# LayerNorm's inverse root as a power on GpSimd, and GpSimd's constants after the first statistics, in a two-layer cross-attention decoder

### What does this kernel compute?

```python
def _ln(x, g, b):
    m = jnp.mean(x, axis=-1, keepdims=True)
    v = jnp.var(x, axis=-1, keepdims=True)
    return (x - m) / jnp.sqrt(v + EPS) * g + b

h = _ln(x, ln1_g, ln1_b)
q = (h @ sa_wq + sa_bq).reshape(Bx, Lx, H, HD) * scale
k = (h @ sa_wk + sa_bk).reshape(Bx, Lx, H, HD)
v = (h @ sa_wv + sa_bv).reshape(Bx, Lx, H, HD)
q = _apply_rope(q, cos[:Lx], sin[:Lx])
k = _apply_rope(k, cos[:Lx], sin[:Lx])
a = _attn(q, k, v, causal=True).reshape(Bx, Lx, E)
x = x + (a @ sa_wo + sa_bo)
h = _ln(x, ln2_g, ln2_b)
...
x = x + (a @ ca_wo + ca_bo)
h = _ln(x, ln3_g, ln3_b)
return x + (jax.nn.gelu(h @ fc1_w + fc1_b) @ fc2_w + fc2_b)
```

### Which lines change?

The inverse root `(variance + eps) ** -0.5` of each of the five norms is computed by a `pow` on GpSimd, from a sum that VectorE writes, and VectorE refines it by the same Newton step as before. ScalarE's square roots, VectorE's reciprocals and the four loads of the square-root table (with the load of the exponential's table behind the second norm) are gone. GpSimd's constants, in another order among themselves, are set when GpSimd comes to the step `("tr", "ln1", 3)` of the list. In the list that step stands behind `stats` of both halves of the first norm and behind `k[0]`, which ends with `("first", ("k", 0))`; `half` of `("k", 0)` comes after it.

```diff
--- before.py
+++ after.py
@@ -174,20 +174,20 @@
     k = [[("proj", "k", c, f) for f in range(KT)] + [("first", ("k", c))] for c in range(NCH)]
     q = {a: [("proj", a, 0, f) for f in range(KT)] + [("first", (a, 0))] for a in ("sa", "ca", "la")}
     cx = [[("ctxk", l, f) for f in range(KT)] + [("first", ("ctxk", l))] for l in range(2)]
-    keys = ([("table", ACT.Sqrt, 0), ("stats", "ln1", 0), ("warm", WARM_START), ("tr", "ln1", 0), ("tr", "ln1", 1),
+    keys = ([("stats", "ln1", 0), ("warm", WARM_START), ("tr", "ln1", 0), ("tr", "ln1", 1),
              ("stats", "ln1", 1)] + k[0] + [("tr", "ln1", 2), ("tr", "ln1", 3)]
             + second(("k", 0)) + q["sa"] + second(("sa", 0)) + k[1]
             + [("v", 0)] + second(("k", 1)) + [("v", 1), ("v", 2), ("v", 3), ("table", ACT.Exp, 0)])
     out = keys + attention("sa", SA_LAG, [[("load", n)] for n in SA_LOADS],
                            [[t] for t in cx[0] + second(("ctxk", 0))] + [[("load", n)] for n in TAIL_LOADS])
-    out += [("table", ACT.Sqrt, 1), ("tr", "oT_sa", 0), ("wo", "sa"), ("stats", "ln2", 0), ("table", ACT.Exp, 1)]
+    out += [("tr", "oT_sa", 0), ("wo", "sa"), ("stats", "ln2", 0)]
     out += [("ctxv", 0), ("tr", "ln2", 0)] + q["ca"]
     out += second(("ca", 0)) + attention("ca", CROSS_LAG)
-    out += [("table", ACT.Sqrt, 2), ("tr", "oT_ca", 0), ("wo", "ca"), ("stats", "ln3", 0), ("table", ACT.Gelu_apprx_tanh, 0)]
+    out += [("tr", "oT_ca", 0), ("wo", "ca"), ("stats", "ln3", 0), ("table", ACT.Gelu_apprx_tanh, 0)]
     out += cx[1][:-1] + [("ctxv", 1), ("tr", "ln3", 0)] + [("load", n) for n in MLP_LOADS]
     out += mlp(0)[:6] + cx[1][-1:] + second(("ctxk", 1)) + [("load", "up1")] + mlp(0)[6:] + [("table", ACT.Exp, 2)]
     out += [("tr", "x3", 0)] + q["la"] + second(("la", 0)) + attention("la", CROSS_LAG)
-    out += [("table", ACT.Sqrt, 3), ("addatt",), ("stats", "ln4", 0), ("table", ACT.Gelu, 0), ("tr", "ln4", 0)]
+    out += [("addatt",), ("stats", "ln4", 0), ("table", ACT.Gelu, 0), ("tr", "ln4", 0)]
     out += [("lnout",)] + mlp(1) + [("store",)]
     seen = {}
     for i, s in enumerate(out):
@@ -272,8 +272,9 @@
         swap = sb("swap", [P, KT, CH])
         part = sb("part", [P, 2, 3, KT * CH], BF16)
         scratch = sb("scratch", [P, 2 * SCRATCH_WARM])
-        std = sb("std", [P, len(norms), CH // P])
-        eps = sb("eps", [P, 1])
+        base = sb("variance_and_eps", [P, len(norms), CH // P])
+        root = sb("inverse_root", [P, len(norms), CH // P])
+        minus_half = sb("minus_half", [P, 1])
         st6 = sb("st6", [P, len(norms), CH // P, 6])
         mv = sb("mv", [P, len(norms), CH // P, 2])
         nw = sb("nw", [P, len(norms), 3, CH // P])
@@ -304,7 +305,8 @@
         s_pv, s_evac = sem("pv_done"), sem("o_evacuated")
         s_lnout = sem("ln4_written")
         s_hid = sem("hid_used")
-        s_mv, s_std, s_eps = sem("variances_ready"), sem("roots_ready"), sem("eps_set")
+        s_mv, s_std, s_half = sem("variances_ready"), sem("inverse_roots_ready"), sem("minus_half_set")
+        s_aggr = sem("variances_aggregated")
         s_shift = sem("scaled_means_ready")
         s_dve, s_pool = sem("dve_chain"), sem("pool_chain")
         block = ctx.enter_context(nc.Block())
@@ -680,7 +682,7 @@
                 dve.wait_ge(s_dve, chain[0])
 
             dve.memset(ones3[:, :], 1.0).then_inc(s_ones3, 1)
-            dve.memset(eps[:, :], EPS).then_inc(s_eps, 1)
+            dve.memset(minus_half[:, :], -0.5).then_inc(s_half, 1)
             dve.memset(ps_o[:, :, :], 0.0)
             for s in ORDER:
                 k = s[0]
@@ -759,17 +761,17 @@
                     link(ins)
                     for t in range(nt):
                         ins = dve.bn_aggr(mv[:, z, t, :], st6[:, z, t, :])
-                    ins.then_inc(s_mv, 1)
-                    dve.wait_ge(s_mv, z + 1)
-
+                    ins.then_inc(s_aggr, 1)
+                    dve.wait_ge(s_aggr, z + 1)
+
+                    dve.tensor_scalar(base[:, z, 0:nt], mv[:, z, 0:nt, 1], EPS, None, ALU.add).then_inc(s_mv, 1)
                     y, v = nw[:, z, 0, 0:nt], nw[:, z, 1, 0:nt]
                     dve.tensor_scalar(v, mv[:, z, 0:nt, 1], EPS, -0.5, ALU.add, ALU.mult)
                     dve.wait_ge(s_std, z + 1)
-                    link(dve.reciprocal(y, std[:, z, 0:nt]))
-                    w = nw[:, z, 2, 0:nt]
-                    link(dve.tensor_tensor(w, y, y, ALU.mult))
+                    w, y0 = nw[:, z, 2, 0:nt], root[:, z, 0:nt]
+                    link(dve.tensor_tensor(w, y0, y0, ALU.mult))
                     link(dve.tensor_tensor(w, w, v, ALU.mult))
-                    link(dve.scalar_tensor_tensor(y, w, 1.5, y, ALU.add, ALU.mult))
+                    link(dve.scalar_tensor_tensor(y, w, 1.5, y0, ALU.add, ALU.mult))
                     if s == LN_ACT:
                         dve.scalar_tensor_tensor(v, mv[:, z, 0:nt, 0], -1.0, y, ALU.mult, ALU.mult).then_inc(s_shift, 1)
                         continue
@@ -876,12 +878,10 @@
                 if k == "table":
 
                     if nth[s] == 0:
-                        act.wait_ge(s_eps, 1)
-                    act.activation(scratch[0:1, nth[s]:nth[s] + 1], eps[0:1, :], s[1])
+                        act.wait_ge(s_half, 1)
+                    act.activation(scratch[0:1, nth[s]:nth[s] + 1], minus_half[0:1, :], s[1])
                 if k == "stats":
                     z, nt = norms[s[1:]], tiles_of[s[1:]]
-                    act.wait_ge(s_mv, z + 1)
-                    act.activation(std[:, z, 0:nt], mv[:, z, 0:nt, 1], ACT.Sqrt, bias=eps[:, :]).then_inc(s_std, 1)
                     if s == LN_ACT:
 
                         act.wait_ge(s_shift, 1)
@@ -965,23 +965,28 @@
                 ins.then_inc(s_pool, 1)
                 pool.wait_ge(s_pool, chain[0])
 
-            pool.memset(bias3[:, :, :].rearrange("p a e -> p (a e)").bitcast(I32), 0).then_inc(s_bclear, 1)
-            pool.wait_ge(s_bclear, 1)
-            pool.memset(cT[:, :, LY:LYP], 0.0).then_inc(s_padded, 1)
-            pool.wait_ge(s_padded, 1)
-            pool.memset(V[:, :, :, HD:HD + 1], 1.0).then_inc(s_ones, 1)
-            pool.wait_ge(s_ones, 1)
-            pool.memset(KA[SROW:SROW + 2].rearrange("r h c f n -> r (h c f n)").bitcast(I32), TWO_ONES).then_inc(s_kones, 1)
-            pool.wait_ge(s_kones, 1)
-
-            pool.wait_ge(s_rows, 16)
-            for i in range(3):
-                pool.tensor_copy(bpart[:, i, :], brow[:, :]).then_inc(s_bpart, 1)
-                pool.wait_ge(s_bpart, i + 1)
-                if i < 2:
-                    link(pool.tensor_tensor(brow[:, :], brow[:, :], bpart[:, i, :], ALU.subtract))
+            def constants_of_start():
+                pool.memset(bias3[:, :, :].rearrange("p a e -> p (a e)").bitcast(I32), 0).then_inc(s_bclear, 1)
+                pool.wait_ge(s_bclear, 1)
+                pool.wait_ge(s_rows, 16)
+                for i in range(3):
+                    pool.tensor_copy(bpart[:, i, :], brow[:, :]).then_inc(s_bpart, 1)
+                    pool.wait_ge(s_bpart, i + 1)
+                    if i < 2:
+                        link(pool.tensor_tensor(brow[:, :], brow[:, :], bpart[:, i, :], ALU.subtract))
+                pool.memset(cT[:, :, LY:LYP], 0.0).then_inc(s_padded, 1)
+                pool.wait_ge(s_padded, 1)
+                pool.memset(V[:, :, :, HD:HD + 1], 1.0).then_inc(s_ones, 1)
+                pool.wait_ge(s_ones, 1)
+                pool.memset(KA[SROW:SROW + 2].rearrange("r h c f n -> r (h c f n)").bitcast(I32), TWO_ONES).then_inc(s_kones, 1)
+                pool.wait_ge(s_kones, 1)
+
+
             for s in ORDER:
                 k = s[0]
+                if s == ("tr", "ln1", 3):
+
+                    constants_of_start()
                 if s == ("place", ("sa", 0)):
 
                     pool.wait_ge(s_masks, 32)
@@ -1010,6 +1015,13 @@
                     pool.wait_ge(s_part[s[1]][1], 1)
                     pool.tensor_tensor(part_of(n, 2, w), rot_of(s[1])[:, :, :], part_of(n, 1, w),
                                        ALU.subtract).then_inc(s_part[s[1]][2], 1)
+                elif k == "stats":
+
+                    z, nt = norms[s[1:]], tiles_of[s[1:]]
+                    pool.wait_ge(s_half, 1)
+                    pool.wait_ge(s_mv, z + 1)
+                    pool.tensor_tensor(root[:, z, 0:nt], base[:, z, 0:nt], minus_half[:, 0:1].to_broadcast([P, nt]), ALU.pow).then_inc(s_std, 1)
+                    pool.wait_ge(s_std, z + 1)
                 elif k == "lnout":
 
                     pool.wait_ge(s_lnrow, 16)
```

### What did one profiled run look like?

How to read it: one execution, slowest core, us unless ns; L and a number is a source line. 1 busy time by engine, 2 the same in 40 slices (tenths; PEclk the granted TensorE clock), 3 DMA queues, 4 the chain that set the end, 5 groups by cost and what they waited for, 6 DMA issues and landing times.

```text
span 216.5 us, 3688 instructions; the slowest of 8 cores (213.4 to 216.5 us)
## 1 busy us (share of the span) xinstructions
PE 176.5 (82%) x1392; PEld 116.0 (54%) x1392; DVE 115.0 (53%) x300; ACT 77.7 (36%) x161; POOL 25.8 (12%) x29
## 2 busy tenths in 40 slices
PE   3767985887899989998696878797997688985993
PEld 1233554541345456566485633586876575454882
DVE  1777999989958987303392851161004286142001
ACT  2065023300235656771600056444351004756220
POOL 8910364000040000000000000001100000005000
PEclk9979999997559999999999699999999999999998
DMA  6970296750064300491004000005650500000001
GB/s 110 281 261 4 63 237 140 175 115 1 0 190 134 101 2 4 121 358 51 3 10 136 1 5 0 0 3 164 173 191 5 147 0 5 1 3 0 0 0 48
DMA packets 12281, 17.56 MB, mean 81 GB/s; under 512 B 1740, under 2 KB 7656, under 8 KB 12136
## 3 DMA queue, kind: packets, MB, share of 16 engines
q1 hardware_dynamic: 9416, 10.35, 18.1%
q10 hardware_dynamic: 2848, 6.97, 10.5%
HBM read 10.51 MB, written 0.26 MB: 50 GB/s over the span
## 4 chain that ended last, share of the span: by engine, by line
PE 52%; DVE 25%; issue 9%; DMA 7%; SPq 3%; ACT 2%; ACTq 0%; DVEq 0%
PE ps_o L638 10%; PE ps_work L653 7%; PE ps_exp L665 6%; PE ps_exp L602 6%; DVE swap L726 5%; PE ps_work L559 4%; PE ps_work L443 3%; PE ps_work L494 3%; SPq L393 3%; DMA KA<-part 2%; PE ps_work L645 2%; DMA xkey<-in_xk 2%; DVE rot L730 2%; DVE ps_work L792 2%; PE ps_work L474 2%
## 5 line engine op out<-in xcount | busy, mean ns | idle before, releaser
L941 ACT ACTIVATE probs<-ps_exp 128x512 f32<-128x512 f32 (+4 forms) x72 | 34.3, 501 | 71.6 <-PE ps_exp L610 48.9
L443 PE MATMUL ps_work<-ones 128*128 128x256 bf16 x274 | 37.4, 276 | 0.9 <-DVE mcol L792 0.8
L443 PEld LDWEIGHTS ps_work<-ones 128*128 128x128 bf16 x274 | 26.3, 99 | 6.7 <-DVE mcol L792 2.4
L792 DVE CUSTOM_DVE_ANT_0 ps_work<-ps_work,mask_wide 128x512 f32<-128x512 f32 x32 | 21.7, 708 | 3.0 <-PE ps_work L559 2.6
L559 PE MATMUL ps_work<-KA,Q_sa 96*128 96x512 bf16 x48 | 21.2, 450 | 1.1 <-DMA KA<-part 1.0
L653 PE MATMUL ps_work<-hT_ln,w_up 128*128 128x256 f32 x64 | 16.2, 381 | 2.4 <-issue 2.4
L811 DVE TENSOR_REDUCE mcol<-ps_work 128x2 f32<-128x308 f32 (+2 forms) x32 | 13.1, 463 | 9.5 <-PE ps_work L563 4.8
L844 DVE TENSOR_TENSOR x<-x,ps_exp 128x512 f32<-128x512 f32 x2 | 1.4, 686 | 31.6 <-PE ps_exp L665 31.6
L602 PE MATMUL ps_exp<-Q_sa,KA 98*128 98x256 bf16 (+7 forms) x128 | 17.0, 241 | 0.0
L665 PE MATMUL ps_exp<-w_down,hid 128*128 128x256 f32 x64 | 16.1, 379 | 0.0
L828 DVE RECIPROCAL rec<-ps_work 128x8 f32<-128x8 f32 x12 | 2.4, 204 | 23.6 <-PE ps_work L645 23.6
(11 more groups left out here) (130 smaller groups left out, 256.2 us busy)
## 6 DMA issues: line engine op xcount, KB each, us to landing
KA<-part SPq DMA_DIRECT2D x12, 256.0 KB, 4.2
Q_sa<-part SPq DMA_DIRECT2D x12, 128.0 KB, 2.8
w_up<-in_fc ACTq DMA_DIRECT2D x2, 512.0 KB, 7.2
w_down<-in_fc ACTq DMA_DIRECT2D x2, 512.0 KB, 9.9
w_down<-in_l1w ACTq DMA_DIRECT2D x2, 512.0 KB, 6.2
w_up<-in_l1w ACTq DMA_DIRECT2D x1, 1024.0 KB, 6.5
KC<-part SPq DMA_DIRECT2D x12, 80.0 KB, 6.6
Q_ca<-part SPq DMA_DIRECT2D x6, 128.0 KB, 2.4
```

The lines of the kernel that those rows point to most:

```text
L443: pe.matmul(dst[:, 0:HALF], ones3[:, :], ones3[:, :].unsqueeze(1).to_broadcast([P, HALF // P, P]), start=True, stop=True)
L792: ins = dve.tensor_tensor_reduce(src[:, :], src[:, :], mask_wide[:, :], 1.0, NEG, ALU.add, ALU.max, dst)
L941: act.activation(dst, src, ACT.Exp, scale=SCALE).then_inc(free(s), 1)
```

### What were the times without the change?

| | |
|---|---|
| device time, median of 2 runs | 218.25 us (217.95 to 218.55) |
| the profiled execution: its own time, its span | 218.34 us, 216.5 us |
| TensorE matmul / VectorE / ScalarE / GpSimd busy | 82% / 53% / 36% / 12% of the span |
| chain that ended last, by engine | TensorE 52%, VectorE 25%, issue 9%, DMA 7%, SyncE queue 3%, ScalarE 2% |
| ScalarE table loads (L880) | 9, of 1283 ns each |
| `KA<-part` transfers | 12 of 256 KB, median 4.2 us from issue to landing |

### Faster or slower?

Run time went up by 4.6%.

The changed kernel took 229.37 us (median of 11 runs), the kernel before 218.88 us on the same chips (median of 10). The ratio, taken from undisturbed runs alone, is 1.046, with a 95% interval of 1.041 to 1.051; on the 218.25 us of before that is 228.3 us.

The account below looks back on a forecast made before the run. The prediction took the chain through VectorE and the transfer of the keys' last part as the bound: 218.25 + 7.0 (block) - 0.8 (start) + 0.9 (power) - 0.3 (table load) = 225.05, rounded to 225.0 us; range 221.3 to 229.0 us.

Parts of the forecast that it names:

- the core of the prediction: First keys: constants land between GpSimd's first subtraction and third part, so VectorE takes the second keys at 44.5, not 37.50 us.
- other than forecast: Second keys: the chain was forecast to run through VectorE and then the transfer of the keys' last part.
- The term for the block: GpSimd's constants, 11.25 us long, end near 38 us and delay VectorE's first part of the second keys by 7.0 us.
- a gain at the start of 0.8 us: First norm: without GpSimd's memset holding VectorE's operation, it is ready about 0.8 us sooner, pulling everything behind it forward.
- the 4.2 assumed: First keys' third part: its transfer takes the median of 4.2 us and lands near 44.5 us.
- Nothing absorbs the delay: Behind the second keys: the chain moves along by 7.0 us; delayed bias rows hold only the value projections, which have room.
- the first load of a table was taken as hidden: ScalarE: the table loads that go were said to be mostly hidden; only one gives back 0.3 us or so.
- The later norms: Three later norms: the power replacing root and reciprocal adds about 0.3 us at each, 0.9 us in all.
- a table load that goes: Behind the second layer norm's root: the deleted load gives back 0.3 us or so.
- the 0.5 to 1 us assumed: Norms: VectorE sum and GpSimd power, whose cost no row showed, were put at 0.5 to 1 us.

### Why was the prediction right, and what it missed at the start?

**The main cause: where the constants stand.** The changed kernel is slower by a ratio of 1.046 because GpSimd sets its constants, a block of 11.35 us, between the first subtraction of the first keys and their third part. That was the core of the prediction, and it held. With the block moved to GpSimd's idle time from 15.0 us on and nothing else changed, the ratio fell to 1.012, so the place makes about 7.4 us of some 10. At the first matmul on the second half of the keys it is 5.9 us in the median of the cores (54.74 against 48.83 us). The other 1.5 us are less than the uncertainty of some 2.4 us that the two intervals leave; in the profiled executions the clock in the last block, on which more below, adds to them. With the place alone changed in the kernel before, the ratio was 1.019, although the first norm came a microsecond sooner there. The chain by which it works is in the profile: the memset of `KA` ends at 39.20 us, the third part at 41.41; VectorE waits 8.09 us until the transfer has landed and takes the second keys' first part at 44.76 us instead of 37.50. From there the chain that ended last runs, other than forecast, through the SyncE queue, whose issues of transfers stand one behind the other until 49.20 us; VectorE's third part was ready at 48.79, so this changes the time little.

**The term for the block was too large, and its agreement is in part luck.** The forecast put the block at 7.0 us, with VectorE's cast at 44.5 us, and a gain at the start of 0.8 us beside it. The cast came 7.26 us later, at 44.76. But 1.21 us of that came from a late start (GpSimd began the first subtraction at 25.79 us instead of 24.58), so the block itself cost 6.05 us. The last transfer of the first keys took 3.2 us from issue to landing, not the 4.2 assumed. The term that was about 1 us too large hid part of the error at the start.

**Nothing absorbs the delay.** It was forecast that all behind would move along. On the slowest core the first matmul on the second keys came 7.98 us later and the residual sum behind the self-attention 7.95 us later (108.70 against 100.75 us); in the median of the cores these are 8.7 and 9.0 us. This step was right.

**The step that failed: a gain of 0.8 us at the start.** It was read from VectorE's operation that was held until GpSimd's memset ended (0.72 us instead of 0.17). That half was right: with the roots left on ScalarE and the constants moved, the first projection started at 12.99 us instead of 14.05. Two things were left out of the sum. The power is longer here, 1.03 us for four columns, than the root (0.30 us) and the reciprocal (0.18 us) that it replaces: with the table's load taken off the path the first projection starts near 14.0 us, so the power takes back nearly all of the gain. And the first load of a table was taken as hidden, but the change also deletes the dummy activation that made it at 0.74 us. ScalarE's first activation is then the copy behind the first transposes, and the load of 1.28 us starts at 11.99 us, when these are done. With the table loaded at the very start the ratio fell from 1.046 to 1.034, and the second keys' first matmul came 2.7 us sooner in the median of the cores. So instead of 0.8 us gained the start lost 1.32 us (15.37 against 14.05 us), and more on cores whose clock fell.

The Trainium skill, page "ScalarE: Activation LUTs", section "Step-by-step: what each stage is for", says that where the needed set is not active the compiler has placed a table load right before the activation; its section "What ACT_TABLE_LOAD costs" gives about 1283 ns for the load and about 1380 ns for a drain beside it. The trace agrees on the load: it carries the line of the activation behind it, waits with it for the transposes, and takes 1283 ns. It shows no drain: ScalarE had been idle, and its copy starts at 13.29 us, right behind the load.

**TensorE's clock fell too.** Between the transposes and the first projection TensorE waited 2.81 us instead of 1.20. All eight cores then ran the first four matmuls of the projection in 2.68 to 3.77 us, where four of eight had run them in 1.97 before; on core 7 the granted clock of that stretch went from 1.00 to 0.50, from 2.4 to 1.2 GHz. The prediction had no term for it. With the table loaded early the wait was 1.53 us and five of eight cores took 1.97 us. The numbers of one execution vary: with waits of 2.81 to 3.02 us none, one and three of eight cores took 1.97 us (the changed kernel, the constants moved forward, more filler further down), with waits of 1.20 to 1.74 us four, five and all eight (the kernel before, the table loaded early, the constants' new place alone). The longer wait and the lower clock go together in these six; no run changed the wait alone.

**The later norms.** Forecast were 0.3 us more at each of three, less 0.3 us for a table load that goes, 0.6 us together. The power takes 0.70 us for two columns, inside the 0.5 to 1 us assumed. From the residual sum to the first matmul behind the norm the slowest core needs 0.27, 0.25 and 0.51 us more than before at the second, third and fourth norm, 1.0 us together. The mechanism is right and the term a little small.

**What stays open.** In the profile of the changed kernel four cores of eight, the slowest among them, begin the last feed-forward block below the full clock; the slowest needs 17.28 us from its first matmul to the residual sum, 14.30 before. The longer wait for the last norm is not by itself the cause: with five more fillers the wait fell from 1.55 to 1.00 us and three cores were still below it, and with the constants moved forward no core was, at 1.55 us. Nor does it decide the outcome: another core of the same execution kept the full clock and reached its last residual sum only 0.37 us before the slowest. What sets the clock there was not found. No run joined the two repairs, the constants ahead of the first subtraction and the table loaded at the start, so whether the power on GpSimd is then slower or faster than the kernel before is open.

### What carries over to other kernels?

When a block of work moves on an engine that walks a list in order, read which step of the list stands right ahead of the new place and what that step waits for; the block starts only then, not when the engine falls idle. Here setting the block ahead of one subtraction instead of behind it was worth about 7.4 us. When an operation that forces a table load is deleted, ask which activation now loads the first table, and whether anything hides it; here a dummy activation at the start did.

### What did the runs show of the hardware?

GpSimd's power took 1.03 us for 128x4 and 0.70 us for 128x2 values, and its memset of two partitions by 8192 words 6.92 us in both places:

```profile
8.81 1.03 POOL L1023 TENSOR_TENSOR inverse_root<-variance_and_eps,minus_half 128x4 f32<-128x4 f32 x1 [8.36 <-DVE variance_and_eps L767]
...
110.83 0.70 POOL L1023 TENSOR_TENSOR inverse_root<-variance_and_eps,minus_half 128x2 f32<-128x2 f32 x1 [37.74 <-DVE variance_and_eps L767]
```

How long GpSimd holds VectorE depends on both operations. Beside the memset a `tensor_scalar` of VectorE took 0.72 us instead of 0.17, and a cast 1.94 us instead of 0.69. A `tensor_tensor` with two inputs in SBUF was not held by it; these rows are from the kernel after:

```profile
32.28 6.92 POOL L981 MEMSET KA<- 2x8192 int32 x1
...
32.93 0.69 DVE L732 TENSOR_TENSOR rot<-rot,swap 128x512 f32<-128x512 f32 x1
```

Beside GpSimd's own `tensor_tensor` (25.79 to 27.92 us) it was, and took 1.13 us instead of 0.43:

```profile
27.07 1.13 DVE L732 TENSOR_TENSOR hid<-hid,swap 128x256 f32<-128x256 f32 x1
...
29.75 0.43 DVE L732 TENSOR_TENSOR hid<-hid,swap 128x256 f32<-128x256 f32 x1
```

The Trainium skill, page "GPSIMD Engine Reference", section "Specifications", names contention on the SBUF interfaces with VectorE instructions in a 2-port mode or with two SBUF inputs. The second pair of rows agrees; the first shows two SBUF inputs at full speed beside a memset.
